# Sorted gather on TensorE: new addresses, a plain fp32 turn, a copy moved to VectorE and an earlier release of the ring

### Which function is being tuned?

```
h = relu(layernorm(x)); x = x + L(h)           # for each of the four layers
# layer 0: sum over edges of relu([h[dst], h[src], edge] @ W1 + b1) @ W2 + b2
# layer 1: sum over edges of h[src] * softmax weight of the edge, then elu
# layer 2: max over edges of (h[dst] - h[src]) @ theta.T + tb + (h @ phi.T + pb)[src]
# layer 3: mean over edges of a three-layer MLP of [h[src], h[dst], edge]
```

### What does the change do?

- The register word that tells which bank each of 11 slots goes to becomes four words of three slots each; addresses are worked out in bytes, once for both matmuls of a slot.
- `sorted_rows` gets two buffers and is turned back in plain fp32, 48 columns wide, where two fp32r parts of together 96 columns were turned; `keep_high` and `keep_low` go. The turn is issued in two halves around the loading of the next words.
- ScalarE copies the turned rows into the ring (`place_scope`), where VectorE added the two parts.
- VectorE copies the sorted slots (`hide_spans`), where ScalarE did (`copy_slots`).
- GpSimd may refill the ring after `turn_in` has read it (`rows_taken`), where it waited for the scan.
- The steps at which scopes are worked on are even, and the rings for layer 2 are loaded ahead of its node stage's end.

```diff
-    PLACE_AT = {1: [], 2: []}
-    for l, at in PLACE_AT.items():
-        for k, scope in enumerate(LAYER_SCOPES[l]):
-            half = SCOPES[scope][0]
-            at.append(max(k * 2 * DUOS // SCOPE_COUNT[l] - 3, CH * (half - 1), *(last + SCOPE_STEPS for last in at[-1:])))
-            assert at[k] <= CH * half - (3 if l == 1 else 1)
-
-    def scopes_at(l, step, lag, early=0):
-
-        return [k for k, at in enumerate(PLACE_AT[l]) if at - lag - (early if k < TURNED_AT_ONCE else 0) == step]
+    DUE = {1: 4, 2: 2}
+    SCOPE_AT = {}
+    for l, scopes in LAYER_SCOPES.items():
+        even = [k * 2 * DUOS // SCOPE_COUNT[l] for k in range(SCOPE_COUNT[l])]
+        ahead = max(3, *(at - CH * SCOPES[scope][0] + DUE[l] for at, scope in zip(even, scopes)))
+        SCOPE_AT[l] = [at - ahead for at in even]
+
+    PLACE_AT = {l: [max(then - 3, CH * SCOPES[scope][0] - 6) for scope, then in zip(LAYER_SCOPES[l], at[1:] + [at[-1] + 3])]
+                for l, at in SCOPE_AT.items()}
+
+    def scopes_at(l, step, lag):
+
+        return [k for k, at in enumerate(SCOPE_AT[l]) if at - lag == step]
...
-    SLOTS_LOAD, MARK, PLACES_LOAD, REDUCE, SPLIT, PLACE = 13, 9, 7, 4, 3, 0
-    SORT_AT, EARLY_PLACE = (5, 3, 1), 2
+    SLOTS_LOAD, MARK, PLACES_LOAD, REDUCE, TURN = 13, 9, 7, 4, (3, 2)
+    SORT_AT = (5, 3, 1)
+    TILE_WORDS = -(-(SLOTS - 2) // TILES_A_WORD)
     for k, sorts in enumerate(SORTS):
-        loads = [PLACE_AT[1][i] - SLOTS_LOAD for i, scope in enumerate(LAYER_SCOPES[1]) if scope in sorts]
-        assert all(PLACE_AT[1][k] - PLACE <= load for load in loads)
+        loads = [SCOPE_AT[1][i] - SLOTS_LOAD for i, scope in enumerate(LAYER_SCOPES[1]) if scope in sorts]
+        assert all(SCOPE_AT[1][k] <= load for load in loads)
     MARKED_EARLY = {1: 2, 2: 1}
...
         slot_onehot = over("K", "S", "slot_onehot", [P, 2, SLOTS, P], f32r)
-        turn_onehot = over("slot_onehot end", "S", "turn_onehot", [P, SCOPE, SCOPE, P], f32r)
-        rows_split = over("turn_onehot end", "S", "rows_split", [P, SCOPE, 2 * D], f32r)
-        place_onehot = over("rows_split end", "S", "place_onehot", [P, SCOPE, P], bf16)
+        turn_onehot = over("slot_onehot end", "S", "turn_onehot", [P, SCOPE, SCOPE, P], f32)
+        place_onehot = over("turn_onehot end", "S", "place_onehot", [P, SCOPE, P], bf16)
         slot_values = over("place_onehot end", "S", "slot_values", [P, SCOPE, SLOTS], bf16)
         span_values = over("slot_values end", "S", "span_values", [P, SCOPE, SCOPE], bf16)
         place_of["G4 end"] = place_of["G"] + RING * TJ * WIDE * 4
         slot_row = over("G4 end", "K", "slot_row", [P, SLOT_RING, P], bf16)
-        sorted_rows = over("slot_row end", "K", "sorted_rows", [P, SCOPE, D], f32)
+        sorted_rows = over("slot_row end", "K", "sorted_rows", [P, 2, SCOPE, D], f32)
         sort_source = over("R", "u", "sort_source", [P, NS], bf16)
         sort_slot = over("sort_source end", "u", "sort_slot", [P, NS], bf16)
         sort_m = over("sort_slot end", "u", "sort_m", [P, NS], bf16)
         sort_t = over("zeros", "e_dst", "sort_t", [P, NS], bf16)
         sort_span = over("sort_t end", "e_dst", "sort_span", [P, NS], bf16)
-        slot_regs = over("sort_span end", "e_dst", "slot_regs", [P, SORT_SETS], i32)
+        slot_regs = over("sort_span end", "e_dst", "slot_regs", [P, SORT_SETS, TILE_WORDS], i32)
         place_iota = over("slot_regs end", "e_dst", "place_iota", [P, P], bf16)
...
         scope_sum = pScope[:, :, :].rearrange("p t c -> p (t c)")
-        turned = pH1[0][:, 0:SCOPE * 2 * D]
+        turned = pH1[0][:, 0:SCOPE * D]
         work = pH2[0]
         slot_sum = work[:, 0:P]
         span_sum = work[:, P:P + SCOPE]
         iota = work[:, 2 * P:3 * P]
         source_id = work[:, CHUNK - 32:CHUNK - 31]
+        SPAN_BYTES, BANK_BYTES = SPAN * D * mybir.dt.size(f32), CHUNK * mybir.dt.size(f32)
+        h_bytes = [part.bitcast(mybir.dt.uint8) for part in h_parts]
+        scope_sum_bytes = scope_sum.bitcast(mybir.dt.uint8)
         rank = pO[0]
...
                 if l == 1:
+                    for i in range(SLOT_RING):
+                        sp.wait_ge(slots_stored[i], 16 * len(range(i, NSC, SLOT_RING)))
+                    sp.wait_ge(turn_marked, SCOPE_COUNT[1])
+                    for k in range(2):
+                        load_slots(k, 2)
+                        load_places(k, 2)
                     for q in range(NQ):
+                        if q == NQ - 2:
+                            sp.wait_ge(hq_stored, 16 * q)
                         sp.wait_ge(hq_copied, 6 * q + 6)
...
                     if l in STREAMED and n >= RING and n % 2 == 0:
-                        pool.wait_ge(scanned[l], (n - RING) // 2 + 1)
+                        pool.wait_ge(rows_taken[l], (n - RING) // 2 + 1)
                     rows, at = (G, idx) if l in MLP else (G4, idx4)
...
-                def copy_slots(k):
-
-                    act.wait_ge(slots_summed, k + 1)
-                    if k >= SLOT_RING:
-                        act.wait_ge(slots_stored[k % SLOT_RING], 16 * (k // SLOT_RING))
-                    act.activation(slot_row[0:SLOTS, k % SLOT_RING, :], slot_sum[0:SLOTS, :], ACT.Copy).then_inc(slots_copied, 1)
-
-                def keep_high(k, l=l):
-
-                    act.wait_ge(rows_reduced, 2 * (SCOPES_BEFORE[l] + k + 1))
-                    if k:
-                        act.wait_ge(scope_turned, SCOPES_BEFORE[l] + k)
-                    act.activation(rows_split[:, :, 0:D], sorted_rows[:, :, :], ACT.Copy).then_inc(high_made, 1)
+                def place_scope(k, l=l):
+
+                    act.wait_ge(scope_turned, SCOPES_BEFORE[l] + k + 1)
+                    half, j = SCOPES[LAYER_SCOPES[l][k]]
+                    slot, n = half * CH % RING, min(CH, NCH - half * CH)
+                    if half >= 2:
+                        act.wait_ge(rows_taken[l], CH // 2 * (half - 1))
+                    act.activation(G4[:, slot:slot + n, j, 0:D], turned[:, 0:n * D].rearrange("p (u d) -> p u d", d=D), ACT.Copy)\
+                       .then_inc(scope_placed, 1)
...
                     for step in range(-SLOTS_LOAD, 2 * DUOS):
+                        for k in [k for k, at in enumerate(PLACE_AT[l]) if at == step]:
+                            place_scope(k)
+                        for k in scopes_at(l, step, TURN[0]):
+                            mark_turn(k, range(0, 2))
+                        for k in scopes_at(l, step, TURN[1]):
+                            mark_turn(k, range(2, SCOPE))
                         if l == 1 and step % 2 == 0 and 0 <= step // 2 + 1 < DUOS:
                             weight_rows(step // 2 + 1)
-                        for i in range(2):
-                            for k in scopes_at(l, step, SORT_AT[i + 1]) if l == 1 else []:
-                                for scope in SORTS[k][i:i + 1]:
-                                    copy_slots(scope)
-                        for k in scopes_at(l, step, REDUCE):
-                            keep_high(k)
-                        for k in scopes_at(l, step, REDUCE - 1):
-                            mark_turn(k, range(0, 2))
-                        for k in scopes_at(l, step, REDUCE - 2):
-                            mark_turn(k, range(2, SCOPE))
-                if l == 0:
-                    for k in range(SORT_LEAD):
-                        copy_slots(k)
                 v = l + 1
...
                 scope = LAYER_SCOPES[l][k]
-                tiles = pe.alloc_register(f"tiles{l}_{k}")
-                pe.reg_load(tiles, slot_regs[scope % SORT_ROWS:scope % SORT_ROWS + 1, scope // SORT_ROWS:scope // SORT_ROWS + 1])
-                return tiles
-
-            def tile_of(tiles, l, k, slot):
+                words = [pe.alloc_register(f"tiles{l}_{k}_{i}") for i in range(TILE_WORDS)]
+                pe.reg_load(words, slot_regs[scope % SORT_ROWS:scope % SORT_ROWS + 1, scope // SORT_ROWS, :])
+                return [pe.snap(word, donate=True, min_val=0, max_val=4 ** TILES_A_WORD - 1) for word in words]
+
+            def slot_bytes(tiles, slot):
                 if slot in (0, SLOTS - 1):
-                    return (SCOPE - 1) * (slot > 0)
-                tile = pe.alloc_register(f"tile{l}_{k}_{slot}")
-                pe.reg_alu(tile, tiles, 2 * (SLOTS - 2 - slot), ALU.logical_shift_right)
-                pe.reg_alu(tile, tile, SCOPE - 1, ALU.bitwise_and)
-                return pe.snap(tile, donate=True, min_val=max(0, slot - PICK_GROUPS + 1), max_val=min(SCOPE - 1, slot))
+                    tile = (SCOPE - 1) * (slot > 0)
+                    return tile * BANK_BYTES, (slot - tile) * SPAN_BYTES
+                word, at = divmod(slot - 1, TILES_A_WORD)
+                least, most = max(0, slot - PICK_GROUPS + 1), min(SCOPE - 1, slot)
+                tile = (tiles[word] & (SCOPE - 1 << 2 * at)).with_bounds(min_val=least << 2 * at, max_val=most << 2 * at)
```

(117 more changed lines are left out.)

### What did one profiled run look like?

One profiled execution on the slowest core, in us unless ns is written; L12 is line 12 of the kernel. 1 busy time (PEld: TensorE's weight loads), 2 busy tenths in 40 slices (PEclk: granted clock), 3 DMA queues, 4 the chain that ended last, 5 costly groups with the idle time before them and its releaser, 6 DMA issues.

```text
span 7660.2 us, 108305 instructions
## 1 busy us (share of the span) xinstructions
PE 6123.4 (80%) x29384; PEld 4409.7 (58%) x29384; DVE 5577.2 (73%) x7908; ACT 3531.7 (46%) x7349; POOL 5409.6 (71%) x5687
## 2 busy tenths in 40 slices
PE   0799999999666666766646999999509999999995
PEld 0677777777454545545434666666306767777674
DVE  6888888888656666666666888888746777777773
ACT  5144444444245555555544555555204555555552
POOL 7777777777756666666665777777777777777776
PEclk9999999999677777777766999999759999999996
DMA  8366666666434434444432555555315555555552
GB/s 327 97 168 158 156 156 156 155 156 155 108 76 97 100 96 99 99 100 96 101 71 69 137 138 135 136 137 135 85 32 134 144 142 144 144 143 142 145 141 81
DMA packets 1085924, 975.17 MB, mean 127 GB/s; under 512 B 583086, under 2 KB 831400, under 8 KB 1085256
## 3 DMA queue, kind: packets, MB, share of 16 engines
q1 hardware_dynamic: 885508, 765.05, 34.5%
q0 software_dynamic: 183184, 160.61, 14.3%
q10 hardware_dynamic: 16692, 42.58, 1.4%
HBM read 601.42 MB, written 366.23 MB: 126 GB/s over the span
## 4 chain that ended last, share of the span: by engine, by line
PE 33%; POOL 18%; issue 10%; DVE 7%; DMA 4%; ACT 2%; SPq 0%; POOLq 0%; ACTq 0%; DVEq 0%
POOL G L842 13%; PE pScope L1221 12%; PE pEven L1247 6%; PE pScope L1139 5%; POOL R L863 2%; PE pEven L1336 2%; DMA G<-table,idx 2%; DVE S L1798 2%; ACT G L1001 2%; PE pScope L1213 1%; DVE slot_onehot L1746 1%; PE pT L1322 1%; DMA G<-table,e_dst 1%; POOL R_hidden L863 1%; PE pScope L1355 1%
## 5 line engine op out<-in xcount | busy, mean ns | idle before, releaser
L842 POOL DMA_INDIRECT G<-table,idx x2770 | 2614.3, 944 | 846.1 <-issue 817.2
L842 POOL DMA_INDIRECT G<-table,e_dst x2218 | 2102.5, 948 | 1111.3 <-issue 636.1
L1660 DVE TENSOR_TENSOR_SCAN K<-mask_f,K,pT 48x512 f32<-48x512 bf16 x782 | 1005.7, 1286 | 764.1 <-PE pT L1322 612.8
L1221 PE MATMUL pScope<-h_high,slot_onehot 128*128 (+1 forms) x2964 | 1391.5, 469 | 11.4
L972 ACT ACTIVATE K<-pT 48x512 f32<-48x512 f32 x782 | 461.7, 591 | 1545.5 <-PE pT L1322 1539.3
L1221 PE MATMUL pScope<-h_low,slot_onehot 128*128 (+1 forms) x2964 | 1167.3, 394 | 0.0
L1221 PEld LDWEIGHTS pScope<-h_high,slot_onehot 128*128 128x128 f32 x2964 | 590.6, 199 | 584.2 <-issue 501.6
L1322 PE MATMUL pT<-ident,G 128*112 128x128 f32 x3128 | 483.7, 278 | 412.5 <-DMA G<-table,idx 410.1
L1139 PE MATMUL pScope<-h_high,edge_onehot_even 128*128 128x480 f32 x1790 | 741.3, 414 | 0.0
L1355 PEld LDWEIGHTS pScope<-ident,S 128*128 128x128 f32 x3128 | 498.5, 203 | 374.9 <-issue 362.5
L1322 PEld LDWEIGHTS pT<-ident,G 128*112 128x112 f32 x3128 | 361.3, 134 | 576.1 <-DMA G<-table,idx 523.0
(11 more groups left out here) (272 smaller groups left out, 11486.0 us busy)
## 6 DMA issues: line engine op xcount, KB each, us to landing
prefix<-O_hidden SPq DMA_DIRECT2D x390, 512.0 KB
mask_f<-same_row SPq DMA_DIRECT2D x392, 256.0 KB, 3.4
prefix<-O SPq DMA_DIRECT2D x194, 512.0 KB
mask_f<-slot_rows SPq DMA_DIRECT2D x228, 416.0 KB
G<-first_rows SPq DMA_DIRECT2D x784, 96.0 KB
mask_f<-place_rows SPq DMA_DIRECT2D x228, 256.0 KB
G<-table,idx POOLq DMA_INDIRECT x2770
first_rows<-zeros ACTq DMA_DIRECT2D x14, 2688.0 KB, 16.1
```

The costliest lines, as they stand in the source:

```text
L842: pool.indirect_dma_start(rows[:, slot, j, 0:widths[l]], None, table[l], bass.IndirectOffsetOnAxis(ap=at[:, n, j:j + 1], axis=0))\
L1221: pe.matmul(scope_sum[:, bass.ds(tile * CHUNK, SPAN * D)], slot_onehot[:, k % 2, slot, :], part[:, bass.ds(slot * SPAN * D - tile * (SPAN ...
L1660: dve.tensor_tensor_scan(K[r, c.slot, :], mask_of(c, r), pT[c.slot % 2][r, :], K[r, (c.slot - 1) % RING, CHUNK - 1:CHUNK], ALU.mult, ALU.add)\
```

### How long did it take before?

| | before |
|---|---|
| median of three runs | 7657.15 us |
| profiled execution, time / span | 7661.99 / 7660.2 us |
| TensorE matmul busy | 6123.4 us, 80% |
| VectorE busy | 5577.2 us, 73% |
| ScalarE busy | 3531.7 us, 46% |
| GpSimd busy | 5409.6 us, 71% |

### What happened to the run time?

The kernel now needs 3.5% less time.

| | before | after |
|---|---|---|
| median of four runs | 7658.74 us | 7385.85 us (7380.91 to 7395.24) |
| ratio | | 0.9647, 95% interval 0.963 to 0.9664 |
| TensorE matmul busy | 6123.4 us, 80% | 6278.6 us, 85% |
| VectorE busy | 5577.2 us, 73% | 5448.2 us, 74% |
| layer 1, first fetch to end of last | 1796.9 us | 1464.5 us |

The change saves 273 us. The two streamed layers moved in opposite directions: layer 1 became 332 us shorter, layer 2 became 62 us longer. The lengths run from the start of GpSimd's first fetch in a layer to the end of its last.

The account below looks back on a forecast made before the run. The prediction took GpSimd's row fetching as the floor of both streamed layers, with layer 1 held above it by ring waits. 7657 - 255 - 25 = about 7377 us, put at 7390 for new ScalarE waits; range 7310 to 7510 us.

Parts of the forecast that it names:

- Layer 1 was to give 255 us: Layer 1: GpSimd's 306.9 us of waits for ring slots were to fall to about 50, saving 255 us.
- layer 2 was to give 25 us: Layer 2: of GpSimd's 75.3 us of ring waits, 39.5 in one wait, 25 us were to go.
- the loop through VectorE: Layer 1: GpSimd waits 306.9 us for scans, VectorE 471.0 for ScalarE's slot copy, TensorE 486.4 for VectorE's marks.
- both cuts: Layer 1's loop: VectorE copies the sorted slots itself, and transposes release GpSimd ahead of scans; together 255 us.
- The fp32 turn costs about the 276 ns of before: Turning rows back in plain fp32, with half the columns, was taken to cost about today's 276 ns.
- The way to the other side: Layer 2: fp32 turn takes twice 276 ns, 4.4 us more a scope, about +340 us; total 7720; slower given 0.05.
- The slack of 1.8 us a scope: Layer 2: TensorE was taken to have some 1.8 us to spare per scope, set against the slower turn.
- fewer register operations count nothing: Layer 2: TensorE's 354.9 us of issue gaps before slot matmuls should shrink, but GpSimd ends last, so nothing counted.

### Why was the prediction right, and where it was not?

**The total.** 7390 us were forecast and 7385.85 us measured, but the closeness is luck: two errors of some 80 us each have opposite signs. Layer 1 was to give 255 us and gave 332; layer 2 was to give 25 us and cost 62.

**Layer 1: its floor is GpSimd's fetching, and it was held above the floor by the loop through VectorE.** Right, and it is the main cause of the outcome: GpSimd no longer waits for ring slots in layer 1. Layer 1 went from 1796.9 to 1464.5 us, with 1173 fetches of 0.944 us and 0.304 us of issue making 1464 us, and GpSimd's ring waits in it from 306.9 to 2.6 us. With both cuts taken out of the changed kernel it took 7627.0 us against 7385.9, and with these two cuts alone the kernel before took 7342.5 us against 7658.7 and its layer 1 1482.9 us. The size was low because I left 50 us of waits standing and counted only those between 2320 and 3900 us of the span, 306.9 us; from the first fetch at 2144.9 us on there were about 361 us (436.8 in both layers, less 75.3 in layer 2). Each of these 96 waits covers the 0.30 us of issue that the fetch needs anyway, 29 us in all, which leaves the 332 us that went.

**That both cuts are needed.** The prediction named them side by side and did not weigh them. One is enough, if it is the release; the copy alone does about two thirds of it. In the kernel before, releasing the ring at the transposes alone gave 7338.3 us, moving the copy alone 7446.1 us, and both 7342.5 us. The release is the strong one since it comes 11.9 us earlier in the mean (10.8 us in one place looked at) in the row of VectorE's work: the scan of two chunks stands behind the transposes of the next two. VectorE still stands 246.2 us for ScalarE's copy then, but the ring's slack covers it. In the full change the order is reversed: undoing the release costs 22 us and undoing the copy 150 us. There ScalarE also places the turned rows and, with the copy undone, stands 595 us for TensorE in layer 1, so a copy behind it comes later. That last step is read from the waits and the chain, and it is not the whole story: with both cuts undone ScalarE stands only 23 us for TensorE's rows (2160 to 3820 us), and VectorE still 490 us for the copy. Neither ScalarE's placing nor the fp32 turn was tried alone in that state, so what makes the copy cost 150 us there stays open.

**The fp32 turn costs about the 276 ns of before.** This is the step that failed. I compared durations of one record, and did not ask how many records a plain fp32 matmul makes. It makes two: 7296 records for 3648 matmuls, 304 ns each in the mean. On the chain at full clock (2.4 GHz) a scope's turn grew from 1.83 us for 16 to 3.61 us for 32, so a record costs 0.11 us of TensorE's time either way, with 48 columns or with 96. With the fp32r turn put back the kernel took 7270.4 us and layer 2 1313.4 us instead of 1439.9; with the second record alone taken away (the low part of each row left out, all else as in the changed kernel), 7266.7 us. The plain fp32 turn therefore costs some 116 us in all by the medians, nearly all of it in layer 2 (126 us between the profiled executions, of which that of the kernel after was 9 us above its median), and is why the full change is slower than the early release alone. The way to the other side that the prediction named, a turn of twice the cost, came true in kind, but its price of 340 us was too high: it added 4.4 us for each scope from the mean duration of one record, in which neighbours overlap, where 1.8 us was added on the chain. The slack of 1.8 us a scope that it set against this was not there either: before the change a scope took TensorE 10.1 us, and one went through every 10.2 us (88 scopes in 900 us). What paid for the longer turn were the faster slot matmuls, which the prediction counted at nothing.

The Trainium skill, FP8 and Floating Point Precision, section TensorE Precision Notes, says that true fp32 takes four passes through the array. The trace shows two records, which together take twice the time of one fp32r matmul of twice the width; it does not show passes inside a record.

**In layer 2 GpSimd ends last, so fewer register operations count nothing.** Only half right. Before the change layer 2 was held as much by TensorE. The chain that ended last there, 4400 to 5300 us of the kernel before, has no GpSimd in it:

```profile
by line: PE pScope L1221 72.3%; PE pEven L1247 17.9%; PE pScope L1213 8.3%; PE pScope L1235 0.9%; issue 0.7%
```

and the kernel after, 4100 to 5000 us, is again mostly TensorE, with ScalarE's marks in between (the view cuts the line off):

```profile
by line: PE pScope L1219 46.6%; PE pEven L1245 32.8%; PE pScope L1210 7.5%; ACT turn_onehot L1029 2.6%; issue 2.5%; DVE sorted_rows L1764 2.2%; ACT turn_onehot L1035 2.2%; DVE S L1793 1.3%; PE pScope L1233 0.8%; DVE O L1803 0.7%; DVE pT L17
```

Here is one scope of each at full clock, first before, then after:

```profile
4478.24 0.42 PE pScope L1213 x2
4478.66 0.86 PE pScope L1221 x4
4479.52 0.42 PE pScope L1213 x2
4479.94 6.47 PE pScope L1221 x22
4486.41 0.09 PE pScope L1235 x4
4486.51 1.83 PE pEven L1247 x16
```

```profile
4347.70 0.80 PE pScope L1210 x2
4348.50 1.60 PE pScope L1219 x4
4350.10 0.73 PE pScope L1210 x2
4350.84 4.79 PE pScope L1219 x22
4355.62 0.09 PE pScope L1233 x4
4355.72 3.61 PE pEven L1245 x32
```

(The first three rows of after are still at half clock; at full clock the same three take 0.41, 0.86 and 0.42 us.) The 22 slot matmuls fell from 6.47 to 4.79 us, and the turn took back what they gave: 10.1 us a scope before, 10.2 us after. What lengthens layer 2 nevertheless are waits of the turn for ScalarE's marks (16 of them, 31.1 us in all). 14 are of 2.1 to 2.3 us, one every 48 us between 3862 and 4484 us, each with some 10 us at half clock that begin at its end; the last section shows one, which cost about 5 us beyond the wait. 14 of them make an estimated 100 us. The kernel before had one such wait, of 6.1 us, and one wait of 39.5 us of GpSimd that is gone. This fits the changed kernel with the fp32r turn and a single register word: its scopes take TensorE nearly as long at full clock (10.1 us), it has none of these waits, and its layer 2 is 99.5 us shorter. No run took the waits away and kept the fp32 turn, so their share is an estimate.

That the shorter slot matmuls are not the words' doing alone follows from two runs with the old single register word: behind the fp32 turn's 3.61 us the 22 matmuls took 4.96 us, behind the fp32r turn's 1.83 us they took 6.43 us. My reading, which no run shows directly, is that TensorE's sequencer, which does the register operations, needs about 10.1 us for one scope's register work and matmuls, and runs ahead while the engine is busy with the long turn. The Trainium skill, TensorE: Matmul & The Clock Gate, in its opening table, gives TensorE a queue of 64 instructions; a turn of 32 records in such a queue would leave it room to run ahead, and the two runs agree, but neither shows the queue itself. So the four words are worth 36 us with the fp32 turn and 26 us with the fp32r turn (7296.3 against 7270.4 us).

**What else gave something.** The kernel before with both cuts took 7342.5 us and the changed kernel with the fp32r turn and the single word 7296.3 us. The 46 us between them (15 in layer 1, 29 in layer 2) belong to what else the change brought: the even steps, the earlier loads for layer 2, two buffers of sorted rows and the turn in two halves. One wait shows part of it: GpSimd stood 29.4 us once at the start of layer 2 with the old steps, and its longest ring wait there with the new ones is 7.0 us. These were not taken apart, nor was ScalarE's placing tried alone.

### What carries over to other kernels?

Look for the instruction that really frees a buffer, and count the distance to it in the engine's own order of work: a release that moved from the scan to the transposes, neighbours in the source, moved 11.9 us in the mean and was worth 320 us alone. Before a cast is dropped in favour of plain fp32, count the records of one matmul and read the time of the whole group from the chain, not the mean of one record. A sum that comes out right can hide two wrong terms: compare it stage by stage. When two engines are near their limits in a stage, price every change by both, and then move work between them: 8 scopes fewer in layer 2 gave 67 us with the slow turn, 16 more in layer 1 gave 38 us with the fast one.

### What was not expected of the hardware?

**A short wait costs TensorE more in clock than in time.** In layer 2 the granted clock was 1.00 before and 0.95 after, with TensorE busy for 1278.6 of 1290 us before and 1368.9 of 1400 us after. In the kernel after the turn waits 14 times, every 48 us, for ScalarE's marks, which wait for the placing, which waits for VectorE's transposes. The table of stretches of the kernel after shows one such place (a few of its rows: start and end, length, then busy time and count for TensorE's matmuls and loads, VectorE, ScalarE and GpSimd, the granted clock, DMA share, GB/s):

```profile
4336.00:4338.00 2.00, 2.00 (x11) 1.72 (x10) 0.24 (x1) 1.97 (x5) 1.39 (x3) 1.00 0.92 269
4338.00:4340.00 2.00, 0.48 (x6) 0.17 (x4) 1.48 (x2) 1.97 (x4) 1.63 (x2) 1.00 0.56 151
4340.00:4342.00 2.00, 1.36 (x7) 1.36 (x7) 2.00 (x6) 0.59 (x1) 0.00 (x0) 0.59 0.18 49
4342.00:4344.00 2.00, 2.00 (x11) 2.00 (x10) 2.00 (x3) 0.00 (x0) 1.34 (x2) 0.50 0.39 96
...
4350.00:4352.00 2.00, 2.00 (x10) 1.55 (x10) 0.00 (x0) 1.97 (x5) 1.70 (x2) 0.85 0.19 36
```

After some 2 us of standing the clock is at half (1.2 GHz) from about 4340.4 until about 4350.6 us (0.59 in the mean of the stretch 4340:4342, 0.85 in that of 4350:4352). The next turn then takes 7.06 us instead of 3.61, and the first eight matmuls after it 3.13 us instead of 1.69: about 5 us lost for 2 us of waiting. Between 4100 and 5000 us the nine longest pieces of the chain are such turns of 7.06 us. A lower clock costs nothing where TensorE has slack: with the fp32r turn in the changed kernel the clock of layer 2 was 0.93 in the mean, and GpSimd fetched at its floor. The fp32r turn with the single word had a clock of 1.00 from 3790 to 5100 us and 1340.4 us for layer 2, although its scopes are no shorter at full clock (10.1 us).

**A matmul of 48 columns costs TensorE what one of 96 costs**, 0.11 us in a row of such, each with its own 128x128 weights: the 16 fp32r matmuls of a turn took 1.83 us with 96 columns, and 1.81 us with 48, the low part left out.
